# A graph layer and an expert layer on one core: where POOL's scatters stand between its gathers

**Profiler page.** How to read it: one execution, slowest core, us unless ns; L and a number is a source line. 1 busy time by engine, 2 the same in 40 slices (tenths; PEclk the granted TensorE clock), 3 DMA queues, 4 the chain that set the end, 5 groups by cost and what they waited for, 6 DMA issues and landing times.

```text
span 1567.4 us, 22044 instructions
## 1 busy us (share of the span) xinstructions
PE 1197.6 (76%) x5524; PEld 887.2 (57%) x5524; DVE 771.2 (49%) x2574; ACT 499.7 (32%) x1094; POOL 1125.8 (72%) x1049
## 2 busy tenths in 40 slices
PE   3377886977688877986887698768887777887992
PEld 1144453645366754765665376546656666666892
DVE  9544355446345553563456255435546354564320
ACT  3300031321033411531343035115243344334771
POOL 3577777777777777777777777777777777774333
PEclk9987788977599986997999699978899899898997
DMA  8966554443345444454454444344444444445332
GB/s 260 313 210 188 151 189 126 117 114 111 122 128 128 115 118 115 119 121 125 119 123 117 115 128 122 108 112 131 116 123 119 112 118 127 119 117 139 65 59 34
DMA packets 128442, 203.62 MB, mean 130 GB/s; under 512 B 23484, under 2 KB 95988, under 8 KB 128192
## 3 DMA queue, kind: packets, MB, share of 16 engines
q0 software_dynamic: 60336, 136.52, 34.7%
q1 hardware_dynamic: 64452, 64.36, 13.2%
q10 hardware_dynamic: 3532, 1.34, 0.3%
HBM read 153.66 MB, written 49.27 MB: 129 GB/s over the span
## 4 chain that ended last, share of the span: by engine, by line
PE 36%; POOL 18%; DMA 18%; issue 12%; DVE 10%; ACT 4%; DVEq 1%; ACTq 0%; SPq 0%; POOLq 0%
PE psum L605 13%; DMA work<-h_rows,srcs 13%; POOL work L533 12%; PE psum L696 8%; PE psum L673 6%; DMA out_dram<-expert_buf,tok_idx 4%; POOL queue L542 3%; POOL out_dram L553 3%; PE psum L618 3%; DVE acc L916 2%; ACT expert_buf L504 1%; PE psum L652 1%; DMA h_rows<-region 1%; PE psum L619 1%; ACT region L440 1%
## 5 line engine op out<-in xcount | busy, mean ns | idle before, releaser
L533 POOL DMA_INDIRECT work<-h_rows,srcs x830 | 835.4, 1007 | 265.9 <-issue 188.9
L605 PE MATMUL psum<-work 128*128 128x257 f32 x1660 | 584.9, 461 | 246.5 <-DMA work<-h_rows,srcs 199.2
L916 DVE TENSOR_TENSOR acc<-acc,psum 128x257 f32 x830 | 350.0, 422 | 594.9 <-PE psum L605 552.0
L605 PEld LDWEIGHTS psum<-work 128*128 128x128 f32 x1660 | 310.1, 218 | 420.8 <-DMA work<-h_rows,srcs 305.9
L553 POOL DMA_INDIRECT out_dram<-expert_buf,tok_idx x105 | 172.1, 1639 | 109.1 <-DMA out_dram<-expert_buf,tok_idx 60.5
L696 PE MATMUL psum<-region,expert_buf 128*128 x840 | 230.6, 424 | 10.5 <-ACT expert_buf L504 8.2
L673 PE MATMUL psum<-expert_buf 128*128 128x128 f32 x1680 | 214.4, 283 | 3.2 <-ACT expert_buf L496 3.2
L673 PEld LDWEIGHTS psum<-expert_buf 128*128 128x128 f32 x1680 | 209.5, 199 | 11.6 <-ACT expert_buf L496 4.3
L696 PEld LDWEIGHTS psum<-region,expert_buf 128*128 128x128 f32 x840 | 173.9, 214 | 47.8 <-issue 21.4
L504 ACT ACTIVATE expert_buf<-psum,b_col 128x128 f32<-128x128 f32 x420 | 119.9, 369 | 159.4 <-PE psum L673 159.1
L809 DVE TENSOR_TENSOR work<-iota,rel 128x1152 f32<-128x1152 f32 x98 | 126.6, 1292 | 56.9 <-PE psum L605 29.4
(11 more groups left out here) (193 smaller groups left out, 780.3 us busy)
## 6 DMA issues: line engine op xcount, KB each, us to landing
expert_buf<-queue SPq DMA_DIRECT2D x105, 130.0 KB
work<-h_rows,srcs POOLq DMA_INDIRECT x830, 2.8
region<-in_L_ffn_W_dram SPq DMA_DIRECT2D x16, 512.0 KB, 6.3
h_rows<-region SPq DMA_DIRECT2D x7, 896.0 KB, 4.9
x_rows<-region SPq DMA_DIRECT2D x7, 896.0 KB, 12.3
own<-h_rows SPq DMA_DIRECT2D x49, 128.0 KB
own<-x_rows SPq DMA_DIRECT2D x49, 128.0 KB
out_dram<-acc SPq DMA_DIRECT2D x49, 128.0 KB, 2.8
```

What stands on the lines that cost most here:

```text
L533: pool.indirect_dma_start(grow[:, t % RING, 0:D], None, h_rows, bass.IndirectOffsetOnAxis(srcs[:, t:t + 1], 0)).then_inc(got[t % RING], 16)
L605: summed.up(pe.matmul(STEP_BANKS[t % BANKS][:, 0:GW], hot[:, k, :], grow[:, t % RING, :], start=True, stop=True))
L916: added.up(dve.tensor_tensor(sums, sums, STEP_BANKS[t % BANKS][:, 0:GW], ALU.add))
```

**Timings so far.**

| | before |
|---|---|
| median of 3 runs | 1570.57 us (1565.23 to 1570.73) |
| profiled execution, its own time | 1570.39 us |
| its span | 1567.4 us |
| PE busy | 1197.6 us (76%) |
| PEld busy | 887.2 us (57%) |
| DVE busy | 771.2 us (49%) |
| ACT busy | 499.7 us (32%) |
| POOL busy | 1125.8 us (72%) |
| granted TensorE clock, mean | 0.879 |
| gathers, line 533 | 830, 1007 ns each |
| queue scatters, line 542 | 98, 1005 ns each |
| adding scatters, line 553 | 105, 1639 ns each |

**Reference program.**

```python
# graph layer: mean of the normed source rows of each node, then a dense layer
h = layernorm(x)
agg = segment_sum(h[src], dst) / max(degree, 1)
x = x + concatenate([h, agg]) @ W.T + b
# expert layer: each row goes to the two best of 8 experts
xn = layernorm(layernorm(x)) * gamma + beta
top_vals, top_idx = top_k(xn @ Wr + br, 2)
w = softmax(top_vals)
y = sum over the two experts e of w_e * (gelu(xn @ W1[e] + b1[e]) @ W2[e] + b2[e])
out = x + y
```

**Modification.**

`AHEAD`, the steps by which POOL's scatters stand behind the step at which their rows are due, goes from 15 to 22. Queue scatters that would come too late for that were put at step 830, behind all gathers; they now stand from step 821. Adding scatters likewise stand from step 825 instead of 830. `begin_at` follows `SCATTER`, so expert tiles up to number 78 begin 7 steps later, tiles 82 to 87 begin 3 steps earlier, and the 17 tiles of the last batch stay at the same steps (861 and on). The scatters of batch 10 go from steps 830 to 833 to 821 to 824, those of batches 11 and 12 stay.

```diff
-    AHEAD = 15
+    AHEAD = RING + 5
...
-    SCATTER = [t + AHEAD if t + AHEAD < STEPS else max(t + 3, STEPS) for t in PLACES]
+    SCATTER = [min(t + AHEAD, max(t + 3, STEPS - 9)) for t in PLACES]
     begin_at = []
     for b in range(NB):
         t = SCATTER[b] + 2 * size(b) + 7
...
-    SENT_AT = [t + 10 + AHEAD if t + 10 + AHEAD < STEPS else max(t + 11, STEPS) for t in begin_at]
+    SENT_AT = [min(t + 10 + AHEAD, max(t + 11, STEPS - 5)) for t in begin_at]
```

**Outcome.** About level: a run takes 0.29% more time than it did.

| | before | after |
|---|---|---|
| median | 1568.24 us (42 runs) | 1572.0 us (42 runs) |
| ratio, with its 95% interval | | 1.0029 [1.002, 1.0038] |
| span of the profiled execution | 1567.4 us | 1571.3 us |
| POOL busy | 1125.8 us | 1125.5 us |
| idle before the adding scatters, in all | 109.1 us | 116.9 us |

The change made the kernel slower by 0.29%; the medians are 3.8 us apart. The forecast was 5.5 us slower.

A forecast was written before the change was run, and what follows sets the result against it. POOL was taken to set the pace. Last places at about 1472 instead of 1458.36, less 7 us from the shorter chain of adding scatters and a little for earlier places, gave +5.5 us: 1576 us, range 1564 to 1586.

The forecast's parts named there:

- The stream does not change: Between 700 and 950 us POOL fills 249.4 of 250 us, so standing 22 steps behind instead of 15 removes no wait.
- One add and four queue scatters more: Ahead of the last gather: 7.0 us more POOL work, part of moving that gather 12 to 13 us back.
- two waits, about 6 us: At step 825 three adding scatters stand together; two wait for the one before, 3.03 us and more each.
- TensorE takes up 2 to 3 us of that: After the last gather, TensorE's slack absorbs 2 to 3 us of the delay, so the last sum comes 10 us later.
- One more expert tile of 3.7 us: Behind the last sum, the last tile's route waits in TensorE's order behind one more expert tile, 3.7 us.
- The end is a chain of adds: After the last places, one of 23 adding scatters is already sent and the others cost nearer 4.6 us: 7 us back.
- another 1.5 us taken off: At the end, a little was taken off for places that come earlier than about 1472, leaving +5.5 us.
- The strongest way to the other side: At the end, TensorE's idle time absorbs the delay and the chain is one add shorter: 1563 us; no separate chance given.

**Why the prediction was right, and where its terms were off.**

The main cause of the measured 0.29%: three adding scatters (adds) now stand together in front of the last four gathers, at a point where every later step hangs on POOL. Each add waits until the one before has landed, so in the trace they hold POOL for 11.0 us, from 1410.22 to 1421.21: 4.7 us of work, 2.98 + 2.97 us of waiting and 0.30 us of issue. With those adds put back behind the gathers, and everything else as changed, the kernel took 0.9951 of the time of before [0.9928, 0.9975] instead of 1.0029; in the traces the last gather came 11.6 us sooner, the last places (the queue rows that POOL's last scatters wait for) 11.2 and the end 11.9. The waits by themselves were measured by moving adds alone: with the same number of adds ahead of the last gather but none waiting for another, 1.0003 [0.9987, 1.0019]; with two more waits, 1.0065 [1.0041, 1.0089].

The adds do not do it alone. With them in front of the last four gathers, but the four queue scatters put back behind all gathers, the kernel took 0.9989 [0.9972, 1.0006], no longer than before. The larger distance gains, and the adds and the queue scatters in front of the last gathers together cost more than it gains.

Point by point:

- The stream does not change, since POOL is full with work there and waits for neither places nor results: right. POOL and its issue filled 249.4 of 250 us both before and after (window 700 to 950 us), and with only the distance changed from 15 to 22 steps the kernel was not slower but faster, 0.9962 [0.995, 0.9974]. The prediction named no gain from it and had its adds only inside a net count of one add more. At least in part the gain comes from work that is not yet due and leaves the front of the last gather: two adds fewer stood there, and the last sum came 3.9 us sooner.
- One add and four queue scatters more, 7.0 us, and two waits, about 6 us, bring the last gather 12 to 13 us back: right in its parts (the waits were 5.95 us), but 0.30 us of each wait is issue time that the sum has already counted with the work, so 12.4 us would have been the sum. Measured 10.8 us. In the two traces the queue scatters ahead of the last gather took 3.0 us more and not 4.0, since some of those before the change were long.
- TensorE takes up 2 to 3 us of that, so the last sum (VectorE adding the product of the last step) comes 10 us later: this term was mis-sized. Before, the last sum was added 9.7 us after the start of the last gather, after the change 5.3 us, and with five adds together still 5.2. So TensorE and VectorE had 4.4 us of slack in this pair of traces, and the sum came 6.4 us later. The slack is also the likely reason why four queue scatters in front of the last gathers cost nothing measurable without the adds (0.9951 against 0.9962, intervals overlap) and about 0.4% with them (1.0029 against 0.9989): the first to come take up the slack, the next ones pay in full. That is argued from the traces and was not tested by a run of its own, and six expert tiles begin 3 steps earlier whenever those scatters do.
- One more expert tile of 3.7 us stands ahead of the last places: the step from the last sum to the places grew from 33.6 to 38.4 us, 4.8 instead of 3.7. The timeline of TensorE shows seven expert tiles' first layers between them, and five before: two more, not one, so 4.8 us is less than the two would take. What a tile adds there is not fixed: with six of them it was 36.4 us with the distance alone and 33.7 us with only the adds early.
- Together the places were to come 14 us later, at about 1472. They came 11.1 us later, at 1468.99.
- The end is a chain of adds, one shorter and a little faster each, so 6.9 us come back: right. From the last places to the end it was 109.5 us with 23 adds left and 102.3 us with 22, so 7.2 us came back. In all eight traces of the kernels here, the end lies behind the last places by 4.6 to 4.8 us for each add that is left.
- The sum: 14 less 6.9, and another 1.5 us taken off for places that might come earlier, gave 5.5 us; 3.8 us between the medians and 3.9 us between the spans were measured. The 1.5 us had no row behind them and made up for half of the 2.9 us by which the places were forecast too late, which is luck. That the spans differ by as much as the medians is luck too, with single executions spread over 12 us and more. Of the stated 1576 us another 2.3 are in the starting point, whose median was 1570.57 us in three runs and 1568.24 in 42.

The strongest way to the other side, that the wait for the last places would hardly move, did not happen: it moved by 11.1 us. Nor is the tile order of the end the cost. With the tiles begun and sent as before the change, the places followed the last sum after 33.7 us again, but one add more was left, and the ratio stayed at 1.0029 [1.0014, 1.0044].

What stays open: with the distance alone the medians are 6 us apart, and the profiled execution, the longest of its eleven, shows 2.6 us of it. Its gathers took 3.1 us more in all than those of the trace before, which would close most of the gap, but what makes some gathers long (some 30 to 40 of the 830 took over 1.5 us in each trace) was not looked for. Two adds are 3.8 us; that they make all of the 6 us was not shown.

**What to carry to other kernels.**

Where one queue serves two purposes, count what stands in front of the last item of the longer chain: work of the other kind in front of it costs its own time and its waits once the slack behind is used up, and the same work behind it fills idle time. An operation that waits for its predecessor must not be put in front of a critical one in bunches; spread between items that are due anyway, its latency is covered (1.0003 instead of 1.0029, with the same work). Read the slack from both sides of the path, here from the last gather to the last sum, before you multiply a delay through.

**What the runs showed of the hardware.**

An adding scatter of 128 rows of 1 KB that waits for the one before starts about 4.5 us after it: 4.99, 4.60, 4.52 and 4.45 us in the run with five adds together, 4.45, 4.48, 4.56 and 4.46 us at the end of the changed kernel. Of these, 1.55 to 1.6 us are POOL's own work and 2.9 to 3.4 us the wait until it may go on. The Trainium skill, page "DMA: Bandwidth & Descriptors", section on the anatomy of one DMA, gives a fixed cost of about 2.0 us beside the bytes, most of it the wait until the write to memory is confirmed. By its fit 131 KB would be 2.3 us, an estimate; the trace has 2.9 us and more behind POOL's own work. No run here varies the size, so how the wait divides between fixed cost and bytes is not shown.

TensorE's granted clock was low behind the gaps in which it waited for gathers. In the changed kernel the same two-pass matmul of a step takes 0.60 us before them and 1.23 us right behind each (timeline of TensorE). The first gap, 4.17 us, stands ahead of the three adds, where POOL's queue scatters and one add stand between the gathers; the second, 7.48 us, is the one that the waits of the adds tear:

```profile
1405.82 0.60 PE L605 MATMUL psum<-work 128*128 128x257 f32 x2
1410.59 1.23 PE L605 MATMUL psum<-work 128*128 128x257 f32 x2 [4.17 <-DMA work<-h_rows,srcs]
...
1424.39 1.23 PE L605 MATMUL psum<-work 128*128 128x257 f32 x2 [7.48 <-DMA work<-h_rows,srcs]
```

The windows of TensorE there (length, busy us, granted clock, DMA share, GB/s) show it at full speed first and near half in the stretches that have the work behind the gaps:

```profile
1396.00:1406.00 10.00, 8.97 (x47) 1.00 0.34 107
1406.00:1410.00 4.00, 0.42 (x2) 0.97 0.89 212
1410.00:1417.00 7.00, 6.09 (x14) 0.53 0.26 48
1417.00:1424.00 7.00, 0.00 (x0) 0.71 0.42 56
1424.00:1431.50 7.50, 7.11 (x31) 0.58 0.40 83
1431.50:1440.00 8.50, 4.79 (x36) 1.00 0.23 70
```

0.53 and 0.58 are mostly the lower level, 1.2 GHz, and 1.00 is 2.4 GHz. So a wait of POOL that starves TensorE can be paid with more than its own length: the matmuls behind it run slower for a while. From the start of the last gather to the last sum the changed kernel has a clock of 0.54 with TensorE busy all of 5.3 us; with the adds spread it has 1.00 and is busy 4.1 of 4.6 us. Long gaps are not the only case, though: with the adds spread, where no gap of TensorE between 1406 and 1421.4 us was over 1.8 us, the clock was 0.55 from 1414 to 1421.4 us all the same. Before the change it was 0.82 from the last gather to the last sum. How much of the end the clock makes was not measured by itself.
